# One key and one two-part value projection for both halves of the heads, values gathered by one fp32 product, tables cleared at the lookups' end

## What was changed

The key weights and the two parts of the value weights are laid out once for all 128 heads: five projections per batch instead of eight. ScalarE distributes each result to the two sets, in the same number of copies per batch. A new semaphore, first_keys, tells that the first set's keys are written. The three bf16 parts and their casts and subtractions go; OHB, OHL and the values are fp32 and one product per group gathers. Turning the next values waits for the gather before it. The clearing stands ahead of the first residual and no longer waits for the normalisation; steps are put in another order.

```diff
-    out += tail(0, m0=4) + [("resid", 0), ("stats", 2)] + tail(1, 1, 0, 4) + tail(1, m0=4) + [("xhat", 2), ("front", 2)]
-    out += [("resid", 1), ("stats", 3)] + proj(0, "k0") + [("xhat", 3), ("clear",)] + keys(0, 0, 1, 2, 3) + [("front", 3)]
-    out += proj(0, "v00", "v01") + [("turn", 0)] + proj(0, "k1", "q0") + [("perm", 0), ("cast", 0, 0), ("hots", 0)]
-    out += proj(0, "v10", "v11") + [("lay", 0), ("cast", 0, 1)] + proj(0, "q1") + [("qt", 0)] + proj(1, "k0")
-    out += keys(1, 0, 1) + [("qm", 0)] + keys(1, 2, 3)
+    out += tail(0, m0=4) + [("clear",), ("resid", 0), ("stats", 2)] + tail(1, 1, 0, 4) + tail(1, m0=4) + [("xhat", 2), ("front", 2)]
+    out += [("resid", 1), ("stats", 3)] + proj(0, "k") + [("xhat", 3)] + keys(0, 0, 1, 2, 3) + proj(0, "v0", "v1") + [("front", 3)]
+    out += [("turn", 0)] + proj(0, "q0", "q1") + [("qt", 0), ("perm", 0), ("hots", 0), ("lay", 0), ]
+    out += proj(1, "k") + keys(1, 0, 1) + [("qm", 0)] + keys(1, 2, 3)
...
-        (0, 0): [("gather", 0, 0), ("gather", 0, 1), ("turn", 1), ("cast", 1, 0), ("hots", 1), ("lay", 1)] + proj(1, "v00", "v01")
-                + [("cast", 1, 1), ("values", 0)],
-        (0, 1): [("perm", 1)] + proj(1, "k1") + keys(2, 0, 1),
+        (0, 0): proj(1, "v0", "v1") + [("gather", 0, 0), ("gather", 0, 1), ("turn", 1), ("hots", 1), ("lay", 1)]
+                + proj(1, "q0") + [("values", 0)],
+        (0, 1): [("perm", 1)] + proj(1, "q1") + keys(2, 0, 1),
         (0, 2): [("gather", 1, 0)] + keys(2, 2, 3) + [("turn", 2), ("hots", 2)],
-        (0, 3): [("gather", 1, 1), ("cast", 2, 0), ("lay", 2)] + proj(1, "v10") + [("values", 1), ("cast", 2, 1)],
-        (1, 0): proj(1, "v11") + [("perm", 2)] + keys(3, 0, 1),
-        (1, 1): proj(1, "q0") + keys(3, 2, 3) + [("combine", 0), ("turn", 3), ("hots", 3)],
-        (1, 2): [("gather", 2, 0)],
-        (1, 3): [("gather", 2, 1), ("lay", 3), ("cast", 3, 0)] + proj(1, "q1") + [("qt", 1), ("values", 2), ("qm", 1), ("cast", 3, 1)],
-        (2, 0): [("gather", 3, 0), ("gather", 3, 1), ("values", 3), ("perm", 3)],
+        (0, 3): [("gather", 1, 1), ("lay", 2), ("values", 1), ],
+        (1, 0): [("perm", 2)] + keys(3, 0, 1),
+        (1, 1): [("gather", 2, 0), ("gather", 2, 1)] + keys(3, 2, 3) + [("hots", 3), ("combine", 0), ("turn", 3), ("values", 2)],
+        (1, 2): [("lay", 3), ("qt", 1), ("qm", 1)],
+        (1, 3): [("gather", 3, 0)],
+        (2, 0): [("gather", 3, 1), ("values", 3), ("perm", 3)],
         (2, 1): [("combine", 1), ("gsplit", 0), ("gsplit", 1)],
         (2, 2): [("gsplit", 2), ("gsplit", 3)],
-        (2, 3): [("oT", 0)] + end(2) + [("stats", 4), ("xhat", 4)],
-        (3, 0): [("gsplit", 4), ("gsplit", 5)],
-        (3, 1): [("front", 4), ("combine", 2)],
+        (2, 3): [("oT", 0), ("gsplit", 4), ("gsplit", 5)],
+        (3, 0): end(2) + [("stats", 4), ("xhat", 4)],
+        (3, 1): [("combine", 2)],
+        (3, 2): [("front", 4)],
...
-PROJ = ("k0", "v00", "v01", "k1", "v10", "v11", "q0", "q1")
+PROJ = ("k", "v0", "v1", "q0", "q1")
...
-        OHB = part(G32 * 4 * 32 // 2).bitcast(bf16)
-        V3 = [part(S).bitcast(bf16) for _ in range(3)]
-        OHL = ht(0, 7 * S, G32 * 32 // 2).bitcast(bf16)
+        OHB = part(G32 * 4 * 32)
+        OHL = part(G32 * 32)
...
                 copied(pool, "foldug", 7)
-                pool.wait_ge(xhat_ready, T * (NORMS.index(2) + 1))
                 nc.gpsimd.memset(OHB, 0.0).then_inc(oh_zero, 1)
...
-                link(nc.scalar.activation(dst[lo, ::-1], src[lo, :], ACT.Copy))
-                nc.scalar.activation(dst[hi, :], src[hi, :], ACT.Copy, scale=scale).then_inc(emptied(name, b), 1)
+                for s, heads in enumerate((lo, hi)):
+                    dst, scale = (KEYS[b][s], -1.0) if name == "k" else (V[b][s][int(name[1])], 1.0)
+                    link(nc.scalar.activation(dst[lo, ::-1], src[heads, :], ACT.Copy))
+                    ins = nc.scalar.activation(dst[hi, :], src[heads, :], ACT.Copy, scale=scale)
+                    if s == 0 and name == "k":
+                        ins.then_inc(first_keys, 1)
+                        act.wait_ge(first_keys, b + 1)
+                    elif s == 0:
+                        link(ins)
+                ins.then_inc(emptied(name, b), 1)
...
                 if n:
-                    dve.wait_ge(v3_ready, n)
+                    full(dve, "gat", n - 1, 1)
                 vb = VB.rearrange("p (c a g) -> p c a g", c=2, a=16)
...
-                    for k in range(3):
-                        ins = nc.tensor.matmul(dst[:, g * 32:(g + 1) * 32], ohb[:, gg],
-                                               v3[k][:, :, :, gg], start=(k == 0), stop=(k == 2))
+                    ins = nc.tensor.matmul(dst[:, g * 32:(g + 1) * 32], ohb[:, gg], vb[:, :, :, gg], start=True, stop=True)
```

More of the change, by code:

```diff
@@ L450, in program @@
         cur[0] = 0
-        WQKV = part(KD * 8 * P).rearrange("p (k n) -> p k n", k=KD)
+        WQKV = part(KD * len(PROJ) * P).rearrange("p (k n) -> p k n", k=KD)
         WQT = part(KD * P).rearrange("p (k n) -> p k n", k=KD)
@@ L455, in program @@
         HIGHG = [U[:, cur_v + i * CHUNK:cur_v + (i + 1) * CHUNK] for i in range(2)]
-        assert cur_v + 2 * CHUNK <= cur[0]
         QS = [[part(S) for _ in range(SETS)] for _ in range(B)]
+        assert cur_v + 2 * CHUNK <= cur[0] - B * SETS * S + S
         KEYS = [[part(S) for _ in range(SETS)] for _ in range(B)]
@@ L483, in program @@
         SUMS = part(T * GR * 20)
-        OHA = [ht(0, 4 * S, G32 * 16), part(G32 * 16)]
+        OHA = [ht(0, 4 * S, G32 * 16), ht(0, 7 * S, G32 * 16)]
+        assert cur[0] <= USIZE - D
         WSDP = U[:, USIZE - D:USIZE]
@@ L550, in program @@
         nega_ready = sem("nega_ready")
+        first_keys = sem("first_keys")
         oh_zero = sem("oh_zero")
@@ L557, in program @@
         weight_ready = sem("weight_ready")
-        vb_ready = sem("vb_ready")
-        v_rest_ready = sem("v_rest_ready")
-        v3_ready = sem("v3_ready")
         top_ready = sem("top_ready")
@@ L722, in clear @@
                 pool.wait_ge(oh_zero, 11)
[L724 to L730, removed]
             def combine(n):
@@ L804, in _ @@
                     clear()
-                elif kind == "cast":
-                    split_values(at[0], at[1] + 1)
                 elif kind == "combine":
@@ L889, in take_projection @@
             def take_projection(b, name):
-                lo, hi = slice(0, 64), slice(64, P)
                 src = full(act, name, b)
-                s = int(name[1])
                 if name[0] == "q":
@@ L896, in take_projection @@
                         act.wait_ge(tables_in, 16)
-                    nc.scalar.activation(QS[b][s], src[:, :], ACT.Relu, scale=SIDE).then_inc(emptied(name, b), 1)
+                    nc.scalar.activation(QS[b][int(name[1])], src[:, :], ACT.Relu, scale=SIDE).then_inc(emptied(name, b), 1)
                     return
[L899 to L902, removed]
-                link(nc.scalar.activation(dst[lo, ::-1], src[lo, :], ACT.Copy))
-                nc.scalar.activation(dst[hi, :], src[hi, :], ACT.Copy, scale=scale).then_inc(emptied(name, b), 1)
+                lo, hi = slice(0, 64), slice(64, P)
+                for s, heads in enumerate((lo, hi)):
[8 more added lines that the diff above has]
+                ins.then_inc(emptied(name, b), 1)
             def silu_gate(p, m):
@@ L991, in _ @@
                                          ACT.Copy).then_inc(onehot_laid, 1)
[L992 to L1001, removed]
                 elif kind == "ot":
@@ L1211, in pick_keys @@
                 if r == 0:
-                    copied(dve, f"k{s}", b)
+                    if s == 0:
+                        dve.wait_ge(first_keys, b + 1)
+                    else:
+                        copied(dve, "k", b)
                 keys = KEYS[b][s]
@@ L1248, in turn_values @@
                 if n:
-                    dve.wait_ge(v3_ready, n)
+                    full(dve, "gat", n - 1, 1)
                 vb = VB.rearrange("p (c a g) -> p c a g", c=2, a=16)
                 for c in range(2):
-                    copied(dve, f"v{s}{c}", b)
+                    copied(dve, f"v{c}", b)
                     ins = nc.vector.transpose(vb[:, c, :, :], V[b][s][c].rearrange("p (a b) -> p a b", b=32))
@@ L1505, in projection @@
                     copied(pe, "xT", B + b, k)
-                at = {"q0": 0, "q1": 1, "k0": 2, "k1": 3, "v00": 4, "v01": 5, "v10": 6, "v11": 7}[n]
+                at = PROJ.index(n)
                 dst = begin(n, b)
@@ L1559, in gather @@
                     pe.wait_ge(onehot_in, 64 * (n + 1))
-                    pe.wait_ge(v3_ready, n + 1)
-                v3 = [v.rearrange("p (c a g) -> p c a g", c=2, a=16) for v in V3]
+                    pe.wait_ge(v_turned, n + 1)
+                vb = VB.rearrange("p (c a g) -> p c a g", c=2, a=16)
                 ohb = OHB.rearrange("p (k j g) -> p g (k j)", g=G32, k=4)
@@ L1794, in spread @@
```

(5 more changed lines are left out.)

## The program it belongs to

```python
def _L0_attn_ref(x, Wq, Wk, Wv, Wo):       # x: 2 x 512 x 256, 128 heads, k = 32, d_head_v = 2
    q = jnp.einsum('bsd,hd->bhs', x, Wq)
    keys = jnp.einsum('bsd,hd->bhs', x, Wk)
    v = jnp.einsum('bsd,ed->bse', x, Wv).reshape(B, S, H, dv).transpose(0, 2, 1, 3)
    k_idx = jnp.argsort(keys, axis=-1)
    k_sorted = jnp.take_along_axis(keys, k_idx, axis=-1)
    v_sorted = jnp.take_along_axis(v, k_idx[..., None], axis=2)
    top_keys, bot_keys = k_sorted[:, :, -k:], k_sorted[:, :, :k]
    top_vals, bot_vals = v_sorted[:, :, -k:, :], v_sorted[:, :, :k, :]
    attn_top = jax.nn.softmax(q[..., None] * top_keys[:, :, None, :], axis=-1)
    attn_bot = jax.nn.softmax(q[..., None] * bot_keys[:, :, None, :], axis=-1)
    out_top = jnp.einsum('bhsk,bhkd->bhsd', attn_top, top_vals)
    out_bot = jnp.einsum('bhsk,bhkd->bhsd', attn_bot, bot_vals)
    out = where(q > 0, out_top, out_bot)   # written out in the reference with q_pos
    return jnp.einsum('bsd,ed->bse', out.transpose(0, 2, 1, 3).reshape(B, S, H * dv), Wo)
```

## The kernel as it stood

| | |
|---|---|
| time, median of 3 (us) | 646.32 (645.42 to 648.94) |
| profiled execution: time, span (us) | 647.75, 645.9 |
| TensorE busy | 577.3 us, 89% |
| VectorE busy | 398.4 us, 62% |
| ScalarE busy | 212.0 us, 33% |
| GpSimd busy | 189.0 us, 29% |
| chain of work that ended last, by engine | PE 75%, DVE 13%, ACT 5%, issue 4%, POOL 1% |
| projections (L1509) and gathers (L1567) in that chain | 5% and 4% |

### Profiler output for the unedited kernel

How to read it: one execution, slowest core, us unless ns; L and a number is a source line. 1 busy time by engine, 2 the same in 40 slices (tenths; PEclk the granted TensorE clock), 3 DMA queues, 4 the chain that set the end, 5 groups by cost and what they waited for, 6 DMA issues and landing times.

```text
span 645.9 us, 7057 instructions
## 1 busy us (share of the span) xinstructions
PE 577.3 (89%) x2500; PEld 369.5 (57%) x2500; DVE 398.4 (62%) x715; ACT 212.0 (33%) x365; POOL 189.0 (29%) x177
## 2 busy tenths in 40 slices
PE   0789899599989989999999999997958798999997
PEld 0334357355536744778778866853315454668886
DVE  7978994999686275235363375557797456564220
ACT  0332110475575347412444155500325411212120
POOL 1100000433133132503814045356341454611000
PEclk9999899797897779999999999998997697999999
DMA  8500200000000000000200000000000000000000
GB/s 327 198 0 1 73 1 1 1 17 16 2 17 17 1 2 2 0 2 1 85 1 0 2 2 0 0 1 0 1 1 0 1 2 0 2 0 1 33 0 33
DMA packets 7106, 13.57 MB, mean 21 GB/s; under 512 B 2032, under 2 KB 5152, under 8 KB 6432
## 3 DMA queue, kind: packets, MB, share of 16 engines
q1 hardware_dynamic: 4480, 7.83, 3.7%
q10 hardware_dynamic: 2592, 5.30, 2.2%
HBM read 11.03 MB, written 1.05 MB: 19 GB/s over the span
## 4 chain that ended last, share of the span: by engine, by line
PE 75%; DVE 13%; ACT 5%; issue 4%; POOL 1%; DMA 0%; DVEq 0%; SPq 0%; ACTq 0%; POOLq 0%
PE bank L1553 23%; PE bank L1642 18%; PE bank L1759 7%; PE bank L1509 5%; PE bank L1567 4%; PE bank L1700 3%; PE bank L1588 2%; PE bank L1718 2%; DVE XH L1152 2%; PE bank L1498 2%; DVE U L1112 2%; ACT U L929 1%; PE bank L1659 1%; PE bank L1600 1%; DVE U L1119 1%
## 5 line engine op out<-in xcount | busy, mean ns | idle before, releaser
L779 POOL TENSOR_TENSOR U<-HT,U 128x512 f32<-128x512 f32 x54 | 58.8, 1108 | 83.4 <-PE bank L1759 44.4
L793 POOL TENSOR_TENSOR RSTD<-VEPS,NHALF 128x4 f32<-128x4 f32 x12 | 14.0, 1164 | 183.9 <-DVE VEPS L1141 183.8
L1759 PE MATMUL bank<-U 128*128 128x512 f32 x96 | 51.6, 643 | 15.2 <-issue 8.7
L1642 PE MATMUL bank<-WDN,HT 128*128 128x256 f32 x256 | 56.6, 379 | 0.0
L1553 PE MATMUL bank<-XTH,WUGH 128*128 128x512 f32 x128 | 55.5, 434 | 0.0
L1304 DVE SCALAR_TENSOR_TENSOR HT<-bank,WSUG,SG 128x512 f32<-128x512 f32 x32 | 23.9, 750 | 48.4 <-PE bank L1553 39.7
L1372 DVE TENSOR_TENSOR bank<-bank,U 128x512 f32<-128x512 f32 x54 | 37.5, 698 | 25.4 <-PE bank L1759 20.0
L1642 PEld LDWEIGHTS bank<-WDN,HT 128*128 128x128 f32 x256 | 48.5, 190 | 7.9 <-issue 1.4
L1553 PE MATMUL bank<-XTL,WUGH 128*128 128x512 f32 x128 | 50.4, 394 | 0.0
L1553 PE MATMUL bank<-XTH,WUGL 128*128 128x512 f32 x128 | 50.3, 393 | 0.0
L1553 PE MATMUL bank<-XT,WGHOST 128*128 128x512 f32 (+1 forms) x96 | 44.3, 615 | 3.9 <-DVE WGHOST L1124 2.1
(11 more groups left out here) (210 smaller groups left out, 1146.4 us busy)
## 6 DMA issues: line engine op xcount, KB each, us to landing
U<-in_w_ug ACTq DMA_DIRECT2D x2, 1024.0 KB, 11.0
U<-in_w_in SPq DMA_DIRECT2D x1, 1344.0 KB, 5.8
U<-in_gu_idx SPq DMA_DIRECT2D x1, 1120.0 KB, 7.5
X<-in_x SPq DMA_DIRECT2D x2, 512.0 KB, 10.2
WDN<-in_w_dn ACTq DMA_DIRECT2D x2, 512.0 KB, 13.7
U<-in_w_qkv SPq DMA_DIRECT2D x1, 1024.0 KB, 4.8
U<-HT SPq DMA_DIRECT2D x16, 64.0 KB, 2.0
CST<-in_cst ACTq DMA_DIRECT2D x1, 892.0 KB, 11.4
```

Of the source, the lines that this page charges most:

```text
L779: nc.gpsimd.tensor_tensor(W[n % WBUFS].rearrange("p (h c) -> p h c", c=HP), xd, ft.unsqueeze(2).to_broadcast([P, NH, HP]), ALU.mult).then_ ...
L1642: ins = nc.tensor.matmul(dst[:, i * D:(i + 1) * D], lhs(2 * j + i), rhs, start=(m == 0 and i == 0), stop=(m == last and i == 1), skip_grou ...
L1759: done(nc.tensor.matmul(dst[:, :], GM4[:, t, lv, :], W[n % WBUFS] if lv else XDT[b][:, t, :], start=(t == 0 and lv == LEVELS - 1), stop=Tr ...
```

## Timing with the edit

Slower: a run takes 5.5% more time than it did.

| | before | after |
|---|---|---|
| time, median of 4 (us) | 646.92 (645.42 to 648.94) | 682.47 (682.27 to 684.33) |
| ratio after to before | | 1.0548 (95% interval 1.0525 to 1.0570) |
| profiled execution, span (us) | 645.9 | 680.5 |
| TensorE busy (us), mean granted clock | 577.3, 0.944 | 599.7, 0.905 |

The changed kernel is 35.6 us slower. TensorE is busy longer although the profile has 152 matmul records fewer. The granted clock is the share of TensorE's full clock that the profile shows as granted: 1.00 is 2.4 GHz, 0.50 is 1.2 GHz. PEld is the loading of weights. The page of the changed kernel shows where: the gather (now L1549) stands among the costliest groups.

The account below looks back on a forecast made before the run. TensorE was taken to bound the kernel where the change acts. Projections (11.9 us) and clearing (5 us) gave 17 us less at most; 2 us off left 15 us, so 631 us, range 622 to 639 us.

Parts of the forecast that it names:

- The gather stays as it is: Attention's value gather: 16 fp32 products, 32 records of 108 ns, were to take 3.5 us, like 48 bf16 products before.
- the way to lose: Gather: fp32 weights read at a 128-byte step load at half rate; eight gathers cost 28 us more, about 659 us; slower: 0.06.
- 15 us of savings: Whole kernel: 17 us at most off TensorE's path, less 2 us lost to the waiting turn, VectorE's sequence and larger tables.
- Fewer projections and no clearing in the way, 17 us: TensorE before attention: six fewer projections save about 11.9 us; moving the table clearing removes about 5 us of idle time.
- the premise that the other engines wait for TensorE: From second transposes at 121.8 us into attention, TensorE runs almost without a gap and the other engines wait for it.
- What was taken off for the turn that waits for the gather, 2 us: Next values' turn waits for the gather (one buffer); with VectorE's sequential steps and doubled tables for DMA, 2 us lost.

## Review

### Why the prediction was wrong

The prediction said 631 us, 15 us faster; the kernel took 682.5 us against 646.9 us. The main cause is the fp32 gather: with the old gather (three bf16 products per group) alone put back, and all else of the change kept, the kernel took 647.3 us; and the kernel before with the fp32 gather alone took 694.3 us. "The stretch" below runs from 122 us, the second transposes of the kernel before, to the first product of the next feed-forward with split weights.

**The gather stays as it is: this step failed.** Eight gathers were to take 3.5 us each as before. The cost came from a time-step projection, 108 ns for a record with fp32 weights. Those weights lie side by side; the gather's table is read at a step of 128 bytes, and there a record took 219 ns (64 records in 14.01 us):

```profile
211.47 14.01 PE bank L1549 x64
...
405.78 1.73 PE bank L1692 x16
```

These are two rows of the changed kernel's chain of work that ended last (start us, us, engine, line, count): two gathers, and the time-step projection, still 108 ns a record. The eight gathers went from 28.2 to 56.5 us. With the weights read from neighbouring places and nothing else changed the kernel took 661.8 us, and the gathers 37.8 us; with the moving values read from neighbouring places it stayed at 682.3 us. So it is the step of the weights that doubles a record at the full clock. The old gather reads its bf16 weights at a step too, of 64 bytes, and takes 71 to 73 ns a record; three of those cost some 219 ns a group where the fp32 product costs two records, 438 ns. The Trainium skill, "Advanced Engine Details and Errata", section "SBUF Cachelines", says that memory lines are 16 bytes long and that reads which find a new line each time pay a penalty. The trace agrees for fp32 weights at the full clock, with 219 against 105 to 108 ns. It also shows bf16 weights 64 bytes apart at 71 ns, and moving values 128 bytes apart that cost nothing. No run used another step, so whether the line or the step of 128 bytes sets the price stays open. The Trainium skill, "TensorE: Matmul & The Clock Gate", section "Weight-path perf modes — Fast Weight Load (FWL) and DoubleRow", says that a faster way of loading 128 weights exists for types other than fp32. The 71 ns of the bf16 records against 105 ns and more of the fp32 ones go with that, though no run here separates that way of loading from the size of the type.

**This was in the prediction as the way to lose.** If weights at a step load at half the rate, eight gathers cost 28 us more: this came, at 28.3 us, and the chance of 0.06 was too low. That the price fits is in part luck. Neighbouring weights gave back only 18.7 us; the gathers stayed 9.6 us above the old ones, because a record with neighbouring fp32 weights takes 105 ns at a granted clock of 1.00 but about 206 ns (33 records in 6.80 us) at 0.50. The prediction reckoned with 108 ns throughout, and put the half clock at nothing. Its time of 659 us was 23 us too low, as it took 15 us of savings off, which did not come, and left out the slower products around: with the fp32 gather TensorE was busy 32.9 us more in the stretch than with the bf16 one, 28.0 us in gathers and 4.9 us in other products, at granted clocks of 0.71 and 0.77. In the second of two fp32 gathers in a row (151 to 158.5 us) the granted clock was 0.50, and the scores that follow the third gather took 2.09 us where they take 1.14 us at the full clock:

```profile
184.21 2.09 PE L1569 MATMUL bank<-U 32*128 32x512 f32 x8
```

**Fewer projections and no clearing in the way, 17 us: right on TensorE, wrong on the time.** With the old gather put back, the projections took 22.4 us where they took 35.3 us, 12.9 us less against 11.9 us forecast, and the wait of 5.58 us beside the clearing was gone. Yet from 112 us, ahead of this stage's first transposes, to the end of the stretch TensorE was busy 10.5 us less (120.9 against 131.4 us) and idle 7.9 us more (24.1 against 16.2 us). The 2.6 us that remain were lost again later. A second step that failed is the premise that the other engines wait for TensorE. Ahead of the first gather VectorE, with the search for the keys and the one-hots, was as full: in the kernel before it was busy 20.35 of 21 us, TensorE 19.61 us (columns: length, PE, PEld, VectorE, ScalarE, GpSimd, granted clock, DMA share, GB/s):

```profile
122.00:143.00 21.00, 19.61 (x66) 10.27 (x66) 20.35 (x49) 13.62 (x20) 6.63 (x7) 0.91 0.05 12
```

After the change TensorE had its work ahead of the first scores done at 128.6 us instead of 140.6 us, but ScalarE got the one-hots to lay only at 132.1 us. And a stall was added: the first scores need a bank whose keys ScalarE copies only after laying the one-hots, a wait of 7.9 us (10.4 us with the old gather). Copying first gave 6.0 us with the old gather (641.3 us) and 4.8 us with the new one; part of the wait moved to the next step on ScalarE.

**What was taken off for the turn that waits for the gather, 2 us: not told apart.** VectorE stood idle 18.1 and 18.5 us ahead of two turns. The profile names no releaser (issue), but the first of these turns starts at 158.81 us, when the gather begun at 144.85 us has just ended (13.86 us):

```profile
DVE HT L1236 <- issue: 36.6, 2, 18.5
```

TensorE's idle time in the stretch was 24.6 us, only 1.5 us more than with the old gather. No run changed this wait alone.

**A small loss that stays open.** Some 2.6 us are lost far from the change, in the state-space layer after 465 us, also with the old gather. The transposes there wait 4.62 us for a normalisation on VectorE instead of 2.02 us, and then run at a granted clock of 0.50 instead of 1.00. No run tells whether the shifted time alone does it. Before and after:

```profile
446.92 1.09 PE L1498 MATMUL bank<-CST,XH 128*128 128x128 f32 x8 [2.02 <-DVE XH L1152]
...
438.60:446.90 8.30, 6.23 (x10) 2.38 (x10) 6.80 (x11) 0.00 (x0) 5.93 (x6) 0.79 0.00 0
446.90:449.00 2.10, 2.08 (x12) 1.32 (x12) 0.66 (x2) 1.08 (x2) 1.93 (x2) 1.00 0.00 0
```

```profile
481.26 1.97 PE L1481 MATMUL bank<-CST,XH 128*128 128x128 f32 x8 [4.62 <-DVE XH L1132]
...
470.40:481.20 10.80, 6.23 (x10) 2.41 (x10) 8.25 (x11) 0.00 (x0) 7.90 (x7) 0.82 0.00 0
481.20:483.30 2.10, 2.04 (x9) 2.04 (x10) 0.61 (x2) 0.63 (x2) 0.00 (x0) 0.50 0.00 0
```

### What to carry to other kernels

Cost a small matmul by its weight load, from a row whose weights have the same type and the same step in memory, and at the granted clock it will run at: here one fp32 product per group replaced three bf16 ones and took twice their time. About two thirds of that went with the weights lying 128 bytes apart (18.7 of 28.3 us). Putting them side by side would help, but would not have made this change pay: with weights read from neighbouring places the kernel still took 661.8 us. And time taken off the busiest engine counts only as far as what it waits for next comes sooner too: here 10.5 us less work came with 7.9 us more waiting, and part of that was one copy behind a laying step in another engine's order.

### What the runs showed of the hardware

A record with fp32 weights 128 bytes apart took about 207 to 219 ns at a granted clock of 1.00 as well as of 0.50. One with neighbouring weights went from 105 ns at 1.00 to about 206 ns at 0.50, so there the step cost next to nothing. A bf16 record, with weights 64 bytes apart, took 71 ns at either. The fp32 gathers had no gap between records, and yet the granted clock fell from 1.00 to 0.50 (2.4 to 1.2 GHz) within the first pair; TensorE being busy in the profile did not keep its clock. The first pair of bf16 gathers in the kernel before, without a gap too, went from 0.96 (143.2 to 146.6 us) to 0.50 (146.6 to 150.1 us).
